# A graph network kernel: block counts by 16 bit comparisons, and another loading and storing order in the first relational loop

### What does this kernel compute?

```python
def _rgcn_conv(x, src, dst, edge_type, W_r, W_root, b):
    seg = dst * r + edge_type
    msg = x[src]
    agg = segment_sum(msg, seg, num_segments=n * r).reshape(n, r, d)
    cnt = segment_sum(ones, seg, num_segments=n * r).reshape(n, r, 1)
    mean = agg / maximum(cnt, 1.0)
    out = einsum('nrd,rdk->nk', mean, W_r)
    return out + x @ W_root + b

for l in range(2):
    h = relu(_rgcn_conv(h, ...)) + relu(h @ res_W[l] + res_b[l])
```

### What does the change do?

In "hist" both operands of the comparison become bf16 tensors made once ahead of the loop, and the result is laid out block by block with the 8 tiles innermost, in four buffers. PE no longer makes one column per tile: two matmuls of 392 columns a chunk use as weights a window of a matrix that is zero but for one column of ones, so that chunk m adds its 784 counts to row m of PSUM and nothing to the others. The first 128 chunks gather in two banks, the other 80 in two more, and ACT copies four times in all. The places are then worked out with chunks on the partitions (seven additions along the tiles, prefix sums over the chunks by five matmuls) in place of the scan and the transposes, and stored in rows of 1568 bytes in place of pieces of 196. All is one block of instructions. POOL fills a 128 x 128 matrix of ones ahead of its other work.

In the first relational loop `relrow` has four places and is loaded two chunks ahead, as soon as the comparison of chunk c - 4 is done; the tables wait as before. The store of `res` is issued by ACT behind its copies.

```diff
-        one = ph.sb("one", [P, 2, K, NB], BF16)
+        half = NB // 2
+        sets = [(0, P), (P, CHUNKS - P)]
+        one = ph.sb("one", [P, 4, NB, K], BF16)
+        block_of, hi16 = ph.sb("block_of", [P, NB, K], BF16), ph.sb("hi16", [P, ET], BF16)
+        slide, ones = ph.sb("slide", [P, 2 * P - 1], BF16), ph.sb("ones", [P, P])
...
+                v = nc.vector
+                v.tensor_copy(block_of[:, :, :], spread(g.iota[:, 0:NB], K)).then_inc(laid, 1)
+                v.tensor_copy(hi16[:, :], g.sort[:, HI, :]).then_inc(laid, 1)
+                v.memset(slide[:, :], 0.0).then_inc(laid, 1)
+                dve.wait_ge(laid, 3)
+                v.memset(slide[:, P - 1:P], 1.0).then_inc(laid, 1)
...
-                def body(c, s, i):
-                    dve.wait_ge(counted, free2(c))
-                    nc.vector.tensor_tensor(one[:, s], repeat(g.iota[:, 0:NB], K),
-                                            spread(g.sort[:, HI, ds(c * K, K)], NB), ALU.is_equal).then_inc(split, 1)
-                pairs(dve, body)
...
-                pe.sem_inc(counted, START)
-
-                def body(c, s, i):
-                    pe.wait_ge(split, ready(c))
-                    pe.wait_ge(kept, free2(c))
-                    for k in range(K):
-                        last = nc.tensor.matmul(ps_n[s][0:NB, k:k + 1], one[:, s, k, :], g.ones16[:, 0:1], start=True,
-                                                stop=True)
-                    last.then_inc(counted, 1)
-                pairs(pe, body)
...
-                def body(c, s, i):
-                    act.wait_ge(counted, ready(c))
-                    alone(act, mark_a)
-                    nc.scalar.activation(cnt[:, ds(c * K, K)], ps_n[s][0:NB, 0:K], ACT.Copy).then_inc(kept, 1)
-                pairs(act, body)
...
+                def blocks(c, q, i):
+                    dve.wait_ge(counted, free4(c))
+                    v.tensor_tensor(one[:, q], block_of[:, :, :], repeat(hi16[:, ds(c * K, K)], NB), ALU.is_equal
+                                    ).then_inc(split, 1)
+                rounds(dve, [(blocks, 0)])
...
-                dve.wait_ge(kept, START + CHUNKS)
-                chain(v.tensor_tensor_scan(cum[:, :], cnt[:, :], cnt[:, :], 0.0, ALU.add, ALU.max))
...
+                for n in range(4):
+                    dve.wait_ge(kept, n + 1)
+                    chain(v.tensor_reduce(total[:, n // 2, n % 2 * half:(n % 2 + 1) * half],
+                                          cnt[:, n // 2, n % 2 * half:(n % 2 + 1) * half, :], AX.X, ALU.add))
                 dve.sem_inc(asked, 1)
-                chain(v.tensor_tensor(cum[:, :], cum[:, :], cnt[:, :], ALU.subtract))
+                chain(v.memset(place[:, :, :, 0], 0.0))
+                for k in range(1, K):
+                    chain(v.tensor_tensor(place[:, :, :, k], place[:, :, :, k - 1], cnt[:, :, :, k - 1], ALU.add))
...
+                chain(v.tensor_scalar(edges[:, :], ps_total[:, 0:NB], float(P - 1), None, ALU.add))
+                floor_by(chain, v, tiles[:, :], edges[:, :], P)
+                chain(v.tensor_scalar(tiles[:, :], tiles[:, :], 1.0, None, ALU.max))
+                chain(v.tensor_tensor_scan(ends[:, :], tiles[:, :], tiles[:, :], 0.0, ALU.add, ALU.max))
+                chain(v.tensor_tensor(tiles[:, :], ends[:, :], tiles[:, :], ALU.subtract))
                 dve.sem_inc(asked, 1)
...
-                    dve.wait_ge(turned, n + 1)
-                    chain(v.tensor_copy(place[:, k:k + m, :].rearrange("p k b -> p (k b)"), ps_t[n][:, 0:m * NB]))
-                chain(v.tensor_copy(parts[:, 0], place[:, :, :]))
-                chain(v.tensor_tensor(rest[:, :, :], place[:, :, :], parts[:, 0], ALU.subtract))
-                chain(v.tensor_copy(parts[:, 1], rest[:, :, :]))
-                chain(v.tensor_tensor(rest[:, :, :], rest[:, :, :], parts[:, 1], ALU.subtract))
-                chain(v.tensor_copy(parts[:, 2], rest[:, :, :]))
-                dve.sem_inc(taken, 1)
+                for n in range(2):
+                    chain(v.scalar_tensor_tensor(total[:, n, :], tiles[:, :], float(P), ps_pre[:, n * P:n * P + NB], ALU.mult,
+                                                 ALU.add))
+                chain(v.tensor_tensor(place[:, :, :, :], place[:, :, :, :],
+                                      total[:, :, :].unsqueeze(3).broadcast_to([P, 2, NB, K]), ALU.add))
+                for a in range(3):
+                    for n in range(2):
+                        chain(v.tensor_copy(parts[:, a, n], place[:, n].rearrange("p b k -> p k b")))
+                    if a < 2:
+                        for n in range(2):
+                            chain(v.tensor_tensor(place[:, n].rearrange("p b k -> p k b"),
+                                                  place[:, n].rearrange("p b k -> p k b"), parts[:, a, n], ALU.subtract))
+                    dve.sem_inc(taken, 1)
...
+                for n, (at, rows) in enumerate(sets):
+                    for m in range(rows):
+                        c = at + m
+                        pe.wait_ge(split, ready(c))
+                        for h in range(2):
+                            last = nc.tensor.matmul(ps_n[2 * n + h][:, 0:half * K], slide[:, P - 1 - m:2 * P - 1 - m],
+                                                    one[:, c % 4, h * half:(h + 1) * half, :].rearrange("p b k -> p (b k)"),
+                                                    start=m == 0, stop=m == rows - 1)
+                        last.then_inc(counted, 1)
...
-                    for j in range(m):
-                        last = nc.tensor.transpose(ps_t[n][:, j * NB:(j + 1) * NB], cum[:, (k + j) * P:(k + j + 1) * P],
-                                                   g.ident[0:NB, 0:NB])
-                    last.then_inc(turned, 1)
...
+            @block.scalar
+            def _(act):
+                for n in range(4):
+                    act.wait_ge(counted, START + (P if n < 2 else CHUNKS))
+                    nc.scalar.activation(cnt[:, n // 2, n % 2 * half:(n % 2 + 1) * half, :].rearrange("p b k -> p (b k)"),
+                                         ps_n[n][:, 0:half * K], ACT.Copy).then_inc(kept, 1)
...
-                sp.wait_ge(taken, 1)
                 for a in range(3):
-                    sp.dma_start(g.place_rows[a, :].rearrange("(j p b) -> p j b", p=P, b=NB), parts[:, a]).then_inc(stored, 16)
-                sp.wait_ge(stored, 48)
+                    sp.wait_ge(taken, a + 1)
+                    for n, (at, rows) in enumerate(sets):
+                        sp.dma_start(g.place_rows[a, at * K * NB:(at + rows) * K * NB].rearrange("(c f) -> c f", f=K * NB),
+                                     parts[0:rows, a, n].rearrange("p k b -> p (k b)")).then_inc(stored, 16)
+                sp.wait_ge(stored, 6 * 16)
...
-            relrow = ph.sb("relrow", [P, 2, CE], BF16)
+            relrow = ph.sb("relrow", [P, 4, CE], BF16)
...
+                    def load_rows(c, q, i):
+                        sp.wait_ge(turned, free4(c))
+                        alone(sp, mark_s)
+                        sp.dma_start(relrow[:, q, :], g.tile_rels.rearrange("t e -> (t e)")[ds(c * CE, CE)]
+                                     .partition_broadcast(P)).then_inc(rel_in[q], 16)
+
                     def load(c, q, i):
                         sp.wait_ge(inverse, free2(c))
-                        sp.dma_start(relrow[:, q % 2, :], g.tile_rels.rearrange("t e -> (t e)")[ds(c * CE, CE)]
-                                     .partition_broadcast(P)).then_inc(rel_in[q], 16)
                         for k, b in enumerate(bases(nc, ENG.SP, g.base, c)):
                             sp.dma_start(table_in[:, q % 2, k, :], g.inv_count[ds(b, P), :]).then_inc(win[q], 16)
-
-                    def store(j, s, m):
-                        sp.wait_ge(copied, (j + 1) * len(groups) + 2)
-                        at = place_of(ENG.SP, j, g.order_at, NB * P - P)
-                        sp.dma_start(next_rows[ds(at, P), :], res[:, s, :]).then_inc(put[s], 16)
-                    slotted(sp, [(load, 2), (store, None, LAG + 4)])
+                    rounds(sp, [(load_rows, 2), (load, 0)])
...
+
+                def store(j, s, m):
+                    at = place_of(ENG.Activation, j, g.order_at, NB * P - P)
+                    act.wait_ge(copied, (j + 1) * len(groups) + 2)
+                    act.dma_start(next_rows[ds(at, P), :], res[:, s, :]).then_inc(put[s], 16)
...
-                                  (copies(groups[0:5]), None, LAG + 2), (copies(groups[5:9]), None, LAG + 3)])
+                                  (copies(groups[0:5]), None, LAG + 2), (copies(groups[5:9]), None, LAG + 3),
+                                  (store, None, LAG + 3)])
...
-                    v.tensor_scalar(memberT[:, q % 2].rearrange("p k e -> p (k e)"), relrow[:, q % 2, :], g.lane[:, 0:1],
```

(35 more changed lines are left out.)

40 lines of the change are left out of this document (12 added, 28 removed).

### Where does the old version spend its time?

The page is one execution under the profiler, slowest core; times in us unless marked ns, Lnnn a source line. Parts: engine busy times, 40 slices in busy tenths (PEclk is TensorE's granted clock), DMA queues, the critical chain, the costliest instruction groups (busy, mean ns, idle before and its releaser), DMA issues. The chain is left out here.

```text
span 18151.6 us, 353694 instructions
## 1 busy us (share of the span) xinstructions
PE 12184.2 (67%) x78268; PEld 9151.3 (50%) x78269; DVE 12774.8 (70%) x30479; ACT 7296.9 (40%) x19211; POOL 11490.6 (63%) x11850
## 2 busy tenths in 40 slices
PE   5434337499997477775777757777587778854444
PEld 4222215366665366664666646666455555633333
DVE  7877769777776788886888868888655555634443
ACT  1111119455554366664666646666341222210000
POOL 1677750177775377774777747777207666767777
PEclk5555555577776555555556555555696777755555
DMA  5333334333334222222222222222494555621111
GB/s 202 94 94 94 94 80 118 91 102 103 103 102 89 53 58 58 58 58 53 58 58 58 58 53 58 58 58 58 146 376 127 149 149 161 176 75 26 26 26 31
DMA packets 1468199, 1674.95 MB, mean 92 GB/s; under 512 B 967419, under 2 KB 1047947, under 8 KB 1436493
## 3 DMA queue, kind: packets, MB, share of 16 engines
q1 hardware_dynamic: 1055441, 1076.43, 20.3%
q0 software_dynamic: 412640, 597.16, 14.9%
HBM read 1072.23 MB, written 604.47 MB: 92 GB/s over the span
## 5 line engine op out<-in xcount | busy, mean ns | idle before, releaser
L1955 POOL DMA_INDIRECT gat_from_src<-gat_src_dram,gat_src_at x4992 | 4817.0, 965 | 2258.2 <-issue 1521.3
L1501 POOL DMA_INDIRECT all_node<-hyp_dst_dram,hyp_src_at x1768 | 1725.8, 976 | 1429.6 <-ACT hyp_src_at L1519 891.5
L2663 PE MATMUL rel_ps_sum<-all_node,rel_msg 128*64 128x128 f32 x6656 | 1421.1, 384 | 1632.7 <-DVEq L2622 1541.0
L2491 POOL DMA_INDIRECT rel_from_src<-typed_dram,rel_src_at x1664 | 1667.2, 1002 | 1240.8 <-ACT rel_src_at L2506 760.6
L2172 PE MATMUL gat_ps_sum<-all_node,gat_msg 128*80 128x128 f32 x9984 | 2270.0, 421 | 42.2 <-DVE gat_msg L2068 7.8
L2663 PEld LDWEIGHTS rel_ps_sum<-all_node,rel_msg 128*64 128x64 f32 x6656 | 1137.9, 199 | 2137.4 <-DVEq L2622 1186.5
L2172 PEld LDWEIGHTS gat_ps_sum<-all_node,gat_msg 128*80 128x80 f32 x9984 | 2060.0, 252 | 102.3 <-issue 43.3
L2491 POOL DMA_INDIRECT rel_from_src<-typed_next_dram,rel_src_at x1664 | 1585.9, 953 | 579.8 <-issue 492.6
L1003 POOL DMA_INDIRECT bucket_dram<-all_node,order_index x1664 | 1614.6, 970 | 531.0 <-issue 506.3
L2116 DVE TENSOR_TENSOR gat_sums<-gat_sums,gat_ps_sum 80x128 f32 x4992 | 1393.4, 279 | 380.7 <-DVE gat_sums L2116 211.9
L2078 DVE TENSOR_TENSOR_SCAN gat_ps_log<-gat_masks,gat_top,gat_ps_log 8x1024 f32<-8x1024 bf16 x624 | 1461.9, 2343 | 228.2 <-DVE gat_sums L2116 219.6
(11 more groups left out here) (520 smaller groups left out, 27399.8 us busy)
## 6 DMA issues: line engine op xcount, KB each, us to landing
typed_dram<-typed_res SPq DMA_DIRECT2D x98, 2080.0 KB
typed_next_dram<-rel_res SPq DMA_DIRECT2D x98, 2080.0 KB
gat_relrow<-in_rows_dram SPq DMA_DIRECT2D x624, 256.0 KB
all_node<-gcn_table_dram SPq DMA_DIRECT2D x1664, 48.0 KB
gat_from_src<-gat_src_dram,gat_src_at POOLq DMA_INDIRECT x4992
bucket_dram<-by_dst_zero POOLq DMA_DIRECT2D x48, 1326.0 KB, 6.7
gsum_rec<-bucket_dram SPq DMA_DIRECT2D x221, 288.0 KB, 2.8
all_node<-lo_rows_dram SPq DMA_DIRECT2D x221, 256.0 KB
```

Of the source, the lines that this page charges most:

```text
L1501: nc.gpsimd.indirect_dma_start(from_dst[:, q, k, :], None, g.hyp_dst[:, :], bass.IndirectOffsetOnAxis(ap=src_at[:, q, k:k + 1], axis=0)).t ...
L1955: nc.gpsimd.indirect_dma_start(from_src[:, q, k, :], None, g.gat_src[:, :], bass.IndirectOffsetOnAxis(ap=src_at[:, q, k:k + 1], axis=0)).t ...
L2491: nc.gpsimd.indirect_dma_start(from_src[:, q, k, :], None, table[:, :], bass.IndirectOffsetOnAxis(ap=src_at[:, q, k:k + 1], axis=0)).then_ ...
L2663: last = nc.tensor.matmul(ps_sum[0:D, k, :], msg[:, q % 2, k, :], member[:, q, k, :], start=True, stop=True)
```

### How fast was the old version?

| what | us |
|---|---|
| median of 3 runs | 18039.54 |
| the three runs | 17998.77, 18039.54, 18139.06 |
| the profiled execution | 18153.58 |
| its span, first to last instruction | 18151.6 |

### Did it help?

Change in run time: -1.3%.

| what | before | after |
|---|---|---|
| median, us | 18089.3 (4 runs, 17998.8 to 18269.5) | 17813.0 (4 runs, 17808.2 to 17825.2) |
| ratio of the two | | 0.9865, 95% interval 0.9815 to 0.9914 |
| the profiled execution | 18153.6 | 17809.1 |
| its span | 18151.6 | 17807.3 |

The kernel is faster by 1.35%. The time lies 63 us above the 17750 forecast and inside its range.

What follows compares the result with a forecast made beforehand. No engine bounds the whole: DVE's compare paces hist, and a ring through SP's store and the target rows slows the first relational loop. Gains 104 + 228 = 332, less 40, from 18039.5 give about 17750 us; range 17660 to 17900.

Steps and rivals of the forecast that it cites:

- The compare of hist: Hist loop: DVE's compare falls from 0.975 to 0.57 us, 0.50 from start to start.
- PE in hist: Hist loop: two matmuls of 392 columns cost 0.87 us a chunk at 1.2 GHz, about 0.44 at 2.4.
- if PE stays at 1.2 GHz: Hist: with PE's clock staying low the loop takes 181 us, the stage ends at 436, 41 us gained.
- Around the loop: Hist ahead of and behind its loop: 3 us of casts and fills ahead, 30 us of DVE work behind.
- The relational loop: First relational loop: quick pace throughout, 1663 x 1.299 = 2160 us against 2388, 228 gained.
- a ring through SP's wait: First relational loop: store, rows, compare, copies, store take 25.7 us for two chunks, against POOL's 20.1.
- their wait goes: two chunks are at least 20 us: First relational loop: rows loaded two chunks ahead end DVE's wait, since they need 8.3 us with a store in front.
- the store on ACT: First relational loop: ACT's 98 store issues lie in its idle time; without that cover they would cost 59 us.
- the 40 us of allowance: Whole kernel: a third of the profiled execution's 114 us above the median, taken off the gain of 332, leaving 292.
- half of hist: Rival, chance 0.20: compare keeps its old price or PE its lower clock; hist gains 34 us, not 104; 17820 us.
- the slow pace is PE's or the tables': Rival, chance 0.15: target rows do not cause the slow pace, first relational loop gains nothing; 17936 us.
- ACT is held by its store: Rival, chance 0.05: issuing the store keeps ACT, indices come late, POOL stands; 510 us cost, net loss 178, 18218 us.

Runs made afterwards that it cites:

- the clears on SP: Kernel after, with the counting stage's 30 clears of the bucket table issued by SP instead of POOL: 17809.0 us, ratio 0.9827 to the kernel before.
- the store a turn later: New counting stage with the old relational loop, SP's store one chunk later in its row: 17808.7 us, ratio 0.9834 to the kernel before.
- the kernel with the rows ahead: Kernel after, with the store issued by SP in its old place, target rows still two chunks ahead: 17813.0 us, ratio 0.9834 to the kernel before.

### Why was the prediction right, and where it was off?

*The compare of hist:* forecast 0.57 us and 0.50 from start to start, measured 0.564 and 0.48. The rate was right, the reason given for it only in part. "The change halves the width of all three operands" is not so: the result was of 16 bits already, and only the two operands change. And the neighbour with 0.52 us a thousand is of float32, so it reaches that rate without any narrowing, while the compare of two float32 operands takes 0.956 us for 784. That it gave the right price is luck; what makes the price are two conditions that the runs show. The estimate of 573 ns, worked out from the Trainium skill's count of cycles ("VectorE: DVE Perf Modes", "Side-by-side: where the cycles go for N=2048 bf16"), stands beside 564. The Trainium skill's rule that every tensor needs 16 bits and step 1 ("VectorE: DVE Perf Modes", "What auto-detection actually checks") agrees with the two runs on width and layout: 0.956 us with both operands in float32, 0.975 with one operand that has a step of 0 in its innermost place. The step of 0 over the blocks in a middle place does no harm.

*PE in hist:* forecast 0.87 us a chunk at 1.2 GHz; until the clock rises the matmuls start 0.327 us apart, 0.65 a chunk. The row of 0.44 was no measure for it: the same form with other weights starts 0.44 apart there at the same granted clock, and why is not shown. The error cost nothing, because the clock rose after 5.9 us, near the few that the forecast allowed. At 0.65 the end "if PE stays at 1.2 GHz" would have been 136 us for the loop, not 181.

*Around the loop:* forecast begin 224, DVE's end 362, order 372; measured 226.3, 359.3, 371.6. The 104 us were right, the way to them half so: I let POOL end at 365 and gave the barrier 2.5 us. POOL was done at 362.6 and 9.0 more went by to the next stage. With the clears on SP it is 1.3 behind DVE. So it is the clears on POOL that end the stage: the last lands 6.1 us after its issue, and the order stage begins 3.4 us behind that, both to 0.02 us in all five profiles in which POOL's clears end last. What takes the 3.4 us isn't shown.

*The relational loop:* forecast 228 on the gathers, measured 194.0. The pace is 1.319 us a gather and not 1.299, which makes this the term of the sum that was furthest off. Another 20.9 us came between the last gather and the second loop, where none were forecast. The diagnosis (a ring through SP's wait) holds; my step "their wait goes: two chunks are at least 20 us" holds too, but gives the edit too much credit: "the store on ACT", priced at nothing and called a cost only, opens the ring by itself.

*The store on ACT costs* about half of what the pace lacks: the gathers span 2190 to 2199 us in the six kernels that have it there, 2172 to 2178 in the three that open the ring with the store on SP, some 0.2 us a slot. The time does not show it: the kernel with the rows ahead differs from the kernel after in this alone, its gathers span 15.9 us less, but in its profile 14 us came back just before and just behind the loop, and both take 17813.0 us. My explanation, that POOL waits for indices which ACT makes late, is wrong. The gathers by line (busy us, mean ns of one, idle before them, of which some 520 us lie ahead of the first), first in the kernel after, then in the one with the store a turn later:

```profile
L2515 POOL DMA_INDIRECT rel_from_src<-typed_dram,rel_src_at x1664 | 1688.1, 1014 | 1026.4 <-ACT rel_src_at L2530 525.9
```

```profile
L2516 POOL DMA_INDIRECT rel_from_src<-typed_dram,rel_src_at x1664 | 1666.2, 1001 | 1027.7 <-ACT rel_src_at L2531 521.6
```

POOL's idle time is the same; the gathers themselves are longer, 1012 to 1017 ns in the six and 1001 to 1005 in the three, and 13 ns x 1664 are 22 us. Why a gather takes longer when ACT issues the store isn't shown. ACT's indices do wait behind its copies and its issue, 38 and 49 us in all, but POOL doesn't feel it. The Trainium skill ("DMA: Bandwidth & Descriptors", "Issuing engines are not separate DMA queues") says that a change of the issuing engine saves only issue time. As to transfers the runs agree, since the store a turn later on SP is as good. But an engine's row of instructions is a queue too, and there the edit ended 797 us of waiting by SP (in the kernel with only the counting stage new), behind which the rows stood.

*The step that failed is the last, the 40 us of allowance.* The sum, 332 us, was made on the profiled execution. From it 18153.6 - 332 = 17821.6 us, 9 above what came. I took it instead from the median of 18039.5 and gave back a third of the 114 us between the two. The kernel after has no slow pace, and the runs of every kernel without it lie within 28 us or less, where those with the old loop spread over 185 and more. So its time does not depend on how much of the slow pace a run of before had, and all 114 had to be given back. The median of three was also a low draw: it came out at 18089 to 18141 in later runs, which moves the gain but not the time after.

That the sum comes so near is in part luck. The two profiles lie 344.3 us apart. The terms that were forecast, 104 and 228, measured 104.8 and 194.0, which is 33 less than their sum; 20.9 us behind the loop and 23.5 in untouched stages, for which no term stood, made up for it.

*What is open:* the 23.5 us between the order stage and the first relational gather, in stages that nobody touched. They vary: this stretch takes 13088.8 to 13093.5 us in the three profiles with the old counting stage and 13065.3 to 13083.1 in the nine with the new one. Some 11.5 of the difference lie in one stage (tiles gsum_..., from the first load of gsum_rec to the last), 539.8 to 539.9 us in the three and 527.7 to 528.3 in the nine; ACT there waits 12.1 to 12.9 us for PE, now 1.6 to 1.9. Why isn't shown.

*The rivals:* "half of hist" is refuted by the compare and the clock, though its 17820 is closer to the time than my 17750; "the slow pace is PE's or the tables'" by the windows, in which PE carries 76 and 78 gathers in 100 us at a granted clock of 0.78 and 0.82; "ACT is held by its store" in size (0.2 us a slot in place of 3.4).

### What carries over to other kernels?

When an engine's row holds a wait for late work in front of loads for early work, move the waiting instruction to where its wait is over: one turn later did as much as four buffers or another engine. Where a loop has two paces, predict the time of a kernel that removes the slow one from the execution that was profiled, and not from the median. Here 16 bit operands took a compare of two tensors from 0.956 to 0.564 us, and only with step 1 in the innermost place of every tensor; the same layout kept the matmul that reads the result from going at half pace.

### What did the runs show that I had not expected?

- Matmuls of 392 columns, each with its own load of weights, start every 0.33 us at a granted clock of 0.50 if it reads neighbouring columns, and every 0.66 if they lie 98 elements apart.
- With the columns apart PE was busy 160 of 160 us and the clock stayed 0.50; with neighbouring columns it rose to 1.00 after 5.9 us. The busy time alone does not tell which level is granted.
- POOL's gathers have no fixed price: 0.952 us each in the middle of their range, but 1.014 on the mean in the first loop of the kernel after (single ones up to 1.616), 1.001 with the store on SP a turn later, and 0.952 in the second loop. The 62 ns between 1.014 and 0.952 are all of the difference between the paces of 1.319 and 1.257 us.
